# Routing and experts of a mixture layer in four parts of 16, 24, 16 and 8 batches instead of three of 20, 32 and 12

## The edit

PART_GROUPS goes from [5, 8, 3] to [4, 6, 4, 2], and with it the tiles: 40, 56, 40 and 24, 160 in all. The first two parts are now both counted and placed within the group loop, the third around tile 14 and the fourth around tile 32. GpSimd scatters two batches of the first part a group instead of three, from group 8 on instead of 9. COMBINED_AT has thirteen units ahead of the last tile and three behind it, where it had ten and six. The fourth part shares the first part's scatter semaphore.

```diff
--- before.py
+++ after.py
@@ -33,7 +33,7 @@
 BEHIND = 22
 
 
-PART_GROUPS = [5, 8, 3]
+PART_GROUPS = [4, 6, 4, 2]
 PARTS = len(PART_GROUPS)
 NB = [n * BG for n in PART_GROUPS]
 BATCH0 = [sum(NB[:a]) for a in range(PARTS)]
@@ -43,13 +43,12 @@
 TILE0 = 1
 
 
-COUNTED_IN = [(BATCH0[a] + NB[a]) // BG + 2 for a in range(PARTS - 1)] + [None]
-COUNT_BEHIND = 18
+COUNTED_IN = [(BATCH0[a] + NB[a]) // BG + 2 for a in range(2)] + [None, None]
+COUNT_BEHIND = [None, None, 14, 32]
 
 UNITS = 4
 
-COMBINED_AT = ([62 + 5 * u for u in range(NB[0] // 4)] + [131 + 4 * u for u in range(5)]
-               + [sum(TILES)] * (NB[1] // 4 - 5 + NB[2] // 4))
+COMBINED_AT = [72, 77, 83, 88, 105, 110, 115, 121, 126, 131, 145, 150, 155] + [sum(TILES)] * 3
 EPS = 1e-5
 BIG = 1.0e30
 
@@ -1584,7 +1583,10 @@
         counted, counts_out, totalled, routed = sem("counted"), sem("counts_out"), sem("totalled"), sem("routed")
 
         experts_loaded = sem("experts_loaded")
-        scattered = [sem(f"scattered{a}") for a in range(PARTS)]
+
+        scattered = [sem(f"scattered{a}") for a in range(PARTS - 1)]
+        scattered.append(scattered[0])
+        scattered_before = [0] * (PARTS - 1) + [NB[0]]
         gathered = [sem(f"gathered{i}") for i in range(UNITS)]
         tile_loaded = [sem(f"tile_loaded{i}") for i in range(4)]
         y_stored = [sem(f"y_stored{i}") for i in range(4)]
@@ -1644,7 +1646,7 @@
             def load(i):
                 a, tile = part_of(i)
                 if tile == 0:
-                    sp.wait_ge(scattered[a], CHOICES * NB[a] * 16)
+                    sp.wait_ge(scattered[a], CHOICES * (scattered_before[a] + NB[a]) * 16)
                 if i > 3:
                     sp.wait_ge(turned, i - 3)
                 sp.dma_start(x_tile[i % 4][:, :],
@@ -1778,8 +1780,9 @@
                     turn_gate(G - 1)
                 if i == LAST_LOGITS - 1:
                     gate_logits(G - 1)
-                if i == COUNT_BEHIND:
-                    count(PARTS - 1, G)
+                for a in range(2, PARTS):
+                    if i == COUNT_BEHIND[a]:
+                        count(a, G)
 
         @block.scalar
         def _(act):
@@ -1859,8 +1862,10 @@
                     relus(i + 1)
                 if i == 2:
                     keep(G - 1)
-                if i == COUNT_BEHIND + 1:
-                    take_counts(PARTS - 1)
+                for a in range(2, PARTS):
+                    if i == COUNT_BEHIND[a] + 1:
+                        take_counts(a)
+                if i == COUNT_BEHIND[-1] + 1:
                     act.wait_ge(diff_done, PARTS)
                     nc.scalar.activation(ediff[:, :], diff[:, :], ACT.Exp).then_inc(ediff_done, 1)
                 if i > 1:
@@ -2091,16 +2096,16 @@
 
             for g in range(G):
                 group(g)
-                for a in range(PARTS - 1):
+                for a in range(2):
                     if g == COUNTED_IN[a] - 1:
                         choose(a, 0)
                         choose(a, 1)
-                if g == COUNTED_IN[0]:
-                    total(0)
-                    place_experts(0)
-                if g == COUNTED_IN[0] + 1:
-                    place_rows(0)
-                    place_tiles(0)
+                    if g == COUNTED_IN[a]:
+                        total(a)
+                        place_experts(a)
+                    if g == COUNTED_IN[a] + 1:
+                        place_rows(a)
+                        place_tiles(a)
                 if g == G - 2:
                     dve.wait_ge(experts_loaded, 16 * (3 + E))
                     for i, expert in enumerate(experts_of(0, 3)):
@@ -2113,32 +2118,27 @@
                 if i + 3 < T:
                     copy_weights(i + 3, chosen_experts[i % 4])
                 finish(i)
-                if i == 1:
-                    total(1)
                 if i == 2:
                     take_logits(G - 2)
-                if i == 4:
-                    place_experts(1)
                 if i == LAST_LOGITS:
                     take_logits(G - 1)
-                    place_rows(1)
-                if i == 11:
-                    place_tiles(1)
-                if i == 14:
-                    choose(2, 0)
-                if i == COUNT_BEHIND - 1:
-                    choose(2, 1)
-                if i == COUNT_BEHIND + 3:
-                    total(2)
-                if i == COUNT_BEHIND + 6:
-                    place_experts(2)
-                if i == COUNT_BEHIND + 9:
-                    place_rows(2)
-                if i == COUNT_BEHIND + 12:
-                    place_tiles(2)
-                if i == COUNT_BEHIND + 15:
+                for a in range(2, PARTS):
+                    mark = COUNT_BEHIND[a]
+                    if i == mark - 4:
+                        choose(a, 0)
+                    if i == mark - 1:
+                        choose(a, 1)
+                    if i == mark + 3:
+                        total(a)
+                    if i == mark + 6:
+                        place_experts(a)
+                    if i == mark + 9:
+                        place_rows(a)
+                    if i == mark + 12:
+                        place_tiles(a)
+                if i == COUNT_BEHIND[-1] + 15:
                     make_shares()
-                if i == COUNT_BEHIND + 16:
+                if i == COUNT_BEHIND[-1] + 16:
                     dve.wait_ge(x_kept, G)
                 for unit in units_behind(i):
                     combine(unit)
@@ -2193,8 +2193,7 @@
                     residual(g + 1)
                 front.power(g + LEAD + 1, 0 if g + LEAD < G else BG, 2 * BG)
                 if g >= begin:
-                    scatter(0, min((g - begin) * 3, NB[0]), min((g - begin + 1) * 3, NB[0]))
-            scatter(0, (G - begin) * 3, NB[0])
+                    scatter(0, 2 * (g - begin), 2 * (g - begin) + 2)
             for a in range(1, PARTS):
                 scatter(a, 0, NB[a])
             for unit in range(len(units)):
```

## The program it belongs to

```python
x = x + tanh(g_xattn[0]) * xattn(layernorm(x), ctx)      # 64 x 128 x 128
n = layernorm(x)
# ffn(n): D_MODEL 128, D_FF 512, 8 experts, top 2
gate_logits = xs @ Wg                                     # xs = n as 8192 x 128
weights, sel = top_k(gate_logits, 2)
weights = softmax(weights, axis=1)
h = relu(einsum('td,edf->etf', xs, W1) + b1[:, None, :])
out_e = einsum('etf,efd->etd', h, W2) + b2[:, None, :]
picked = out_e[sel, tok[:, None]]
out = x + tanh(g_ffn[0]) * einsum('tk,tkd->td', weights, picked)
```

## The kernel as it stood

| what | value |
|---|---|
| time, median of 3 runs | 1859.11 us |
| the profiled execution's own time | 1865.63 us |
| its span | 1863.4 us |
| TensorE matmul busy | 1617.5 us, 87% |
| VectorE busy | 1388.1 us, 74% |
| ScalarE busy | 1172.3 us, 63% |
| GpSimd busy | 1116.2 us, 60% |
| scatters (L2163), gathers (L2175) | 128 and 128 |
| TensorE busy, 1750 to 1800 us | 49.1 of 50 us |
| TensorE busy, 1800 to 1863 us | 3.2 of 63 us |
| GpSimd busy, 1800 to 1863 us | 43.1 of 63 us |

### One profiled run, no edit

How to read it: one execution, slowest core, us unless ns; L and a number is a source line. 1 busy time by engine, 2 the same in 40 slices (tenths; PEclk the granted TensorE clock), 3 DMA queues, 4 the chain that set the end, 5 groups by cost and what they waited for, 6 DMA issues and landing times. The chain is left out here.

```text
span 1863.4 us, 48218 instructions
## 1 busy us (share of the span) xinstructions
PE 1617.5 (87%) x16574; PEld 1233.4 (66%) x16574; DVE 1388.1 (74%) x4213; ACT 1172.3 (63%) x5394; POOL 1116.2 (60%) x1152
## 2 busy tenths in 40 slices
PE   6899999999988998899999999977989497899960
PEld 3566666666656775566666666665757497899960
DVE  5899999998885777788888888863774475475662
ACT  3888788887864443677777777753534265566640
POOL 3888888888653565656565656432227267760476
PEclk9999999999998998899999999978979699999985
DMA  3000000080000000000000000004001133342342
GB/s 108 13 8 13 8 13 7 8 225 2 2 2 1 1 1 4 4 5 4 6 4 5 4 6 2 2 2 125 27 24 60 40 96 100 107 131 75 100 126 75
DMA packets 116351, 72.03 MB, mean 39 GB/s; under 512 B 18832, under 2 KB 109968, under 8 KB 116112
## 3 DMA queue, kind: packets, MB, share of 16 engines
q1 hardware_dynamic: 98896, 47.85, 9.2%
q0 software_dynamic: 8192, 16.79, 3.2%
q10 hardware_dynamic: 9024, 4.33, 0.9%
HBM read 36.42 MB, written 32.51 MB: 37 GB/s over the span
## 5 line engine op out<-in xcount | busy, mean ns | idle before, releaser
L733 ACT ACTIVATE s_e<-bank,a_nmax 128x128 f32<-128x128 f32 (+1 forms) x2048 | 674.0, 372 | 161.8 <-DVE a_nmax L890 160.8
L1144 POOL TENSOR_TENSOR s_e<-s_e,a_rden 128x512 f32<-128x512 f32 (+1 forms) x512 | 443.2, 869 | 343.9 <-DVE a_rden L907 342.3
L733 ACT ACTIVATION_READ_ACCUMULATOR s_e<-bank,a_nmax 128x1 f32 x2048 | 475.9, 232 | 0.0
L543 PE MATMUL bank<-ident,s_e 128*128 128x128 f32 (+1 forms) x2048 | 326.0, 287 | 87.5 <-POOL s_e L1144 87.1
L543 PEld LDWEIGHTS bank<-ident,s_e 128*128 128x128 f32 (+1 forms) x2048 | 233.5, 147 | 234.8 <-POOL s_e L1144 197.1
L890 DVE TENSOR_REDUCE a_nmax<-bank 128x4 f32<-128x512 f32 (+1 forms) x512 | 283.4, 575 | 33.2 <-PE bank L524 33.0
L1842 ACT ACTIVATE f_he<-bank,f_w 128x128 f32<-128x128 f32 x608 | 173.4, 368 | 98.4 <-PE bank L1750 97.7
L899 DVE TENSOR_TENSOR s_eT<-bank,later 128x512 f32<-128x512 f32 x256 | 175.5, 685 | 47.0 <-PE bank L543 43.1
L2175 POOL DMA_INDIRECT f_h<-y_slots,f_slot_no x128 | 126.9, 992 | 113.3 <-DMA y_slots<-f_y 75.5
L903 DVE COPY s_eT<-bank 77x512 f32<-77x512 f32 x256 | 173.2, 676 | 15.6 <-PE bank L543 15.2
L1750 PE MATMUL bank<-f_xT,f_w 128*128 128x128 f32 x1216 | 166.3, 281 | 13.1 <-issue 10.9
(11 more groups left out here) (187 smaller groups left out, 2666.9 us busy)
## 6 DMA issues: line engine op xcount, KB each, us to landing
f_x<-x_slots SPq DMA_DIRECT2D x152, 64.0 KB
y_slots<-f_y SPq DMA_DIRECT2D x152, 64.0 KB
x_slots<-zeros SPq DMA_DIRECT2D x1, 4608.0 KB, 29.0
s_xin<-in_x SPq DMA_DIRECT2D x16, 256.0 KB, 2.9
f_xin<-in_x SPq DMA_DIRECT2D x16, 256.0 KB, 2.9
out<-xr ACTq DMA_DIRECT2D x16, 256.0 KB
x_slots<-zeros SPq DMA_DIRECT2D x1, 3072.0 KB, 13.3
x_slots<-zeros SPq DMA_DIRECT2D x1, 2048.0 KB, 26.9
```

Of the source, the lines that this page charges most:

```text
L543: last = nc.tensor.transpose(ps_t[j % 2][0:keys, bcols(b)], e[:, j, b, :], w.ident[:, :])
L733: last = nc.scalar.activation(e[:, j, b, :], ps_s[j][:, b * keys:b * keys + keys], ACT.Exp, bias=nmax[:, j, b:b + 1], accum_out=den[:, n % ...
L1144: nc.gpsimd.tensor_tensor(e[:, j, :, :], e[:, j, :, :], by, ALU.mult).then_inc(e_scaled, 1)
```

## A guess before measuring

TensorE's tiles, then GpSimd's gathers, bound the end. Eight tiles add 17 us, the closed hole returns 13, 16 gathers remain behind the last tile: span about 1837 against 1863.4. With less early waiting, 1831 us, 8 in 10 between 1817 and 1847.

## On the chip

New time over old: 0.983, so faster.

The changed kernel takes 1827.66 us (median of 4 runs, 1826.02 to 1832.37) against 1860.49 us before, measured beside it: 32.8 us less, a ratio of 0.983 with a 95% interval of 0.981 to 0.986. Measured again in another session it took 1828.81 us (5 runs) against 1861.46, ratio 0.982 (0.979 to 0.984).

What follows compares the result with a forecast made beforehand.

Steps and rivals of the forecast that it cites:

- The tail: Behind the last tile: only 16 gathers stay, 2 us for the last store, 20 of gathers, 7.6 after the last gather.
- Eight more tiles, 17 us: TensorE's expert tiles: 160 instead of 152 at 2.1 us each add 17 us.
- a little less waiting in the early tiles: Early expert tiles: slightly less waiting, taken with the 1837 us span to reach 28 us off the 1859 median.
- The hole of 13 us closes: TensorE's wait for the second part's rows: 48 scatters from about 1470 end by about 1532, giving back 13 us.
- The group loop costs in its middle what it saves at its end: Group loop: second part's routing moved to the middle loses about 13 us, taken as equal; tile 0 stays near 1472.
- The way to the other side: Loop routing costs 20 us instead of 12, thirteen early combines wait 2 us each: near 1865 us; slower over 0.5%: 0.03.

## Looking back

### Why the prediction was right, and where it was not

The forecast was 1831 us with a range of 1817 to 1847; measured were 1827.66 and 1828.81. The main cause is the one it named: GpSimd's gathers no longer pile up behind the last tile, where 28.7 of the 32.9 us between the two profiled spans were gained.

- **The tail: right.** It was said that 88 back-to-back gathers set the old end, and that only 16 would stay behind the last tile: 2 + 20 + 7.6 = 29.6 us. The profile of the changed kernel has 30.5 us from the last tile to the end (2.7 to the first gather, 20.3, and 7.5 after the last one's start), where 42 of the 88 gathers made it 59.2. Two further kernels show that this is the cause. With three parts of 16, 24 and 24 batches, which has the hole closed as well and 8 tiles fewer, 69.2 us lie behind the last tile and the kernel took 1845.98 us. With four parts of 20, 32, 8 and 4 the gathers of the second part started at 1744.6 us and the queue ran without a break to 1856.3; the kernel took 1865.48 us against 1861.62, no gain, though only 4 batches were left for the last part. What counts is that, at each part's last tile, the gathers still to be done fit under the tiles still to come.
- **Eight more tiles, 17 us: right in kind.** The tiles take 2.04 us each, so 16 us. The forecast's 2.1 us a tile, the old tiles' time less the hole alone, still held the slow matmuls after the hole and a stop of 5.0 us at 1631 us; this made the last tile late in the forecast, 1808 against 1800.0 us, and the span 1837 against 1830.5. The stop had a cause that the forecast did not name: VectorE's first combine waited 5.75 us for gathers that had started at 1616.9 us, and held the weight copies behind it. The changed kernel starts its gathers at 1598.4 us, and the stop is gone. With the parts at 20, 32, 8 and 4 batches and the first combine at its old tile it stayed (5.6 us). About 2 us were taken off the sum for "a little less waiting in the early tiles"; 8 would have been right. This term was mis-sized, on the safe side.
- **The hole of 13 us closes: right.** The second part's 48 scatters ran from 1470.4 to 1534 us (1470 to 1532 said), and tile 40 started near 1559. With the second part's totals and slot numbers put back among the first tiles, TensorE stopped 6.4 us at tile 40 and then lost 2.6 us to slow matmuls, and the tiles took 339.5 us instead of 326.7. The kernel took 1834.38 us against 1828.81, and the intervals of the two ratios overlap, so what the hole is worth in the whole time is shown by the trace alone.
- **The group loop costs in its middle what it saves at its end: right as a sum.** The second part's routing, moved from the end of the loop to its middle, was taken to cost as much as it saves, and it does: from the group stage to the first tile it is 201.9 us before and 200.3 after. Within this the prediction missed a part. It took the 11.2 us wait for the first tile as given. It is not: the first part is now small enough (16 batches for 20) that its scatter can be finished two groups before the end. The change spreads it over two batches a group instead, down to the last group, and keeps a wait of 12.0 us. With three batches a group and nothing else altered the wait is gone and the kernel took 1816.04 us against 1828.81. So the slower scatter of the first part gives nothing and forgoes about 9 us by the trace, 12.8 by the times.
- **The way to the other side, slower by a costly routing in the loop and by combines that wait: did not come.** The loop with its routing got no longer, as said above. VectorE's waits for gathers in the changed kernel are 20.6 us in two waits, 13.0 and 7.6, and both lie behind the last tile; none of the thirteen early combines waited.

The time that an indirect DMA keeps GpSimd busy is not the transfer's: the last gather is busy for 0.94 us, and its data has arrived 2.5 us after its start. The Trainium skill, "Perfetto Trace Analysis", section "DMA Instruction — SWDGE (GPSIMD)", says that the profiler's time ends when the descriptors (the orders to the DMA engines) are made and not when the data has moved. The trace agrees. "DMA: Bandwidth & Descriptors" of the Trainium skill, section "Anatomy of one DMA — SWDGE (gpsimd) path", fits a DMA's time as 2.0 us plus its bytes over 436,000. For 64 KB that is an estimate of 2.15 us each; the scatters of the kernel before land in 2.2 us by the median. A queue of them is not priced by that latency: the 16 gathers behind the last tile start 1.25 us apart.

### What to carry to other kernels

Where one engine works through a queue behind another, cut the work so that the follower's backlog at every cut fits under what the leader still has to do; the size of the last part alone decides nothing while an earlier part's backlog lasts. Price the tail by the follower's start-to-start spacing times what is left, and check the cost of finer cuts (here rounding to whole tiles, 2.04 us each) against it. And look at what the first item of the next stage waits for: a few short transfers placed behind a long chain cost the chain and not only themselves.

### What was not expected of the hardware

- Work that was 5 us long by its own durations (four scatters) held TensorE for 12 us: 3.9 us passed before the first of them started, in which GpSimd waited for VectorE's norm and computed the power, and 4.1 us after the last of them started, for its landing and the load of the tile.
- After a stop of 6.4 us, in the kernel with the second part placed late, three of TensorE's blocks of eight matmuls took 1.92 us instead of 1.06, at a granted clock of 0.50. In the hole of the kernel before, from 1580 to 1590 us, the granted clock was 0.50 of full speed, the 1.2 GHz level; from 1570 to 1580 it was 0.89. In these rows a stop costs more than its length.
- The stages before the one that was edited ended between 1264.0 and 1272.9 us in the profiles of kernels that share their code. Differences of 5 us between medians of four runs are not told apart by times alone here, and a comparison stage by stage in the trace tells more.
